# Scatter of routed rows and low half of the rotated queries and keys: their order on GpSimd

## The diff under test

In GpSimd's step the piece `scatter` (lag 7) moves one place up, ahead of `qk_low` (lag 0). Nothing else is changed.

```diff
                 at(i, p, 5, scaled, 1)
                 at(i, p, 3, q2_low)
                 at(i, p, 2, scaled, 0)
+                at(i, p, 7, scatter)
                 at(i, p, 0, qk_low)
-                at(i, p, 7, scatter)
                 at(i, p, 5, ln_rstd_of, 2)
                 at(i, p, 5, ln3_shift_of)
             run(pool, step)
```

## What the kernel has to compute

```python
x = x + self_attention(layernorm(x))          # 16 heads of 8, rope on q and k, causal
x = x + cross_attention(layernorm(x), ctx)    # 16 heads of 8
n = layernorm(x)
probs = softmax(n @ router_w); top1 = argmax(probs)   # 8 routes, 7 have an expert
routed = sum_e (top1 == e) * ((n @ up_w[e]) * silu(n @ gate_w[e])) @ down_w[e]
shared = ((n @ sup_w) * silu(n @ sgate_w)) @ sdown_w
out = x + 2 * probs[top1] * routed + shared
```

## Baseline

| | before |
|---|---|
| median of 3 runs | 1115.76 us (1115.01 to 1116.67) |
| the profiled execution's own time | 1107.31 us |
| its span | 1105.5 us |
| PE busy | 1031.6 us, 93% |
| PEld busy | 867.1 us, 78% |
| DVE busy | 862.1 us, 78% |
| ACT busy | 751.2 us, 68% |
| POOL busy | 628.5 us, 57% |
| chain that ended last | PE 84%, DMA 4%, issue 3%, SPq 3%, others 1% or less |
| granted clock of TensorE | 0.991 |

### One profiled run, no edit

The page is one execution under the profiler, slowest core; times in us unless marked ns, Lnnn a source line. Parts: engine busy times, 40 slices in busy tenths (PEclk is TensorE's granted clock), DMA queues, the critical chain, the costliest instruction groups (busy, mean ns, idle before and its releaser), DMA issues.

```text
span 1105.5 us, 49998 instructions
## 1 busy us (share of the span) xinstructions
PE 1031.6 (93%) x16240; PEld 867.1 (78%) x16241; DVE 862.1 (78%) x2853; ACT 751.2 (68%) x1557; POOL 628.5 (57%) x1488
## 2 busy tenths in 40 slices
PE   1779999999999999999999999999998899999996
PEld 0557887777777777777777777777787789999995
DVE  3348888888888888888888888888886557777774
ACT  0357778877788778887787877888775235555552
POOL 0345666666666666666666666666654214444443
PEclk9889999999999999999999999999999999999998
DMA  6122011100010001100101000110000032222220
GB/s 146 47 76 67 25 30 37 26 25 27 26 32 24 24 27 25 33 24 24 27 25 33 24 24 25 27 33 25 26 26 25 26 92 69 72 71 69 70 68 6
DMA packets 66662, 44.43 MB, mean 40 GB/s; under 512 B 24135, under 2 KB 61451, under 8 KB 66592
## 3 DMA queue, kind: packets, MB, share of 16 engines
q1 hardware_dynamic: 55424, 30.35, 10.8%
q0 software_dynamic: 5312, 12.18, 3.2%
q10 hardware_dynamic: 5856, 0.99, 0.5%
HBM read 23.96 MB, written 18.29 MB: 38 GB/s over the span
## 4 chain that ended last, share of the span: by engine, by line
PE 84%; DMA 4%; issue 3%; SPq 3%; ACT 1%; DVE 1%; ACTq 1%; POOL 1%; DVEq 0%; POOLq 0%
PE pv L1198 11%; PE scores L1383 6%; PE scores L1388 6%; PE ro L1400 5%; PE scores L1076 5%; PE scores L1247 5%; PE ro L1255 5%; PE pj L1221 5%; PE scores L1240 4%; PE scores L1110 4%; PE st L1311 4%; PE ro L1207 4%; PE ro L1231 3%; SPq L391 3%; PE scores L1093 3%
## 5 line engine op out<-in xcount | busy, mean ns | idle before, releaser
L991 ACT ACTIVATE arena<-scores 128x1024 f32<-128x1024 f32 (+1 forms) x256 | 261.5, 1021 | 80.5 <-PE scores L1110 61.5
L668 DVE TENSOR_REDUCE arena<-scores 128x8 f16<-128x1024 f32 (+1 forms) x256 | 252.4, 1006 | 24.2 <-PE scores L1102 22.5
L913 ACT ACTIVATE arena<-st 128x128 f16<-128x128 f16 (+2 forms) x256 | 153.3, 599 | 7.7 <-PE st L1311 3.9
L1198 PE MATMUL pv<-arena 128*32 128x128 f32 (+1 forms) x4096 | 140.1, 278 | 0.1
L448 POOL TENSOR_TENSOR arena<-arena,neg_half 128x1 f32<-128x1 f32 x192 | 106.4, 554 | 29.3 <-POOL arena L439 11.2
L1198 PEld LDWEIGHTS pv<-arena 128*32 128x32 f32 (+1 forms) x4096 | 105.3, 110 | 16.0 <-issue 4.6
L913 ACT ACTIVATE arena<-arena 128x512 f16<-128x512 f32 (+2 forms) x192 | 92.4, 482 | 16.4 <-DVE arena L709 10.5
L1076 PE MATMUL scores<-causal 32*128 32x128 bf16 x2048 | 94.5, 219 | 6.8 <-DMA arena<-arena 4.3
L1076 PEld LDWEIGHTS scores<-causal 32*128 32x128 bf16 x2048 | 59.5, 93 | 42.3 <-issue 33.0
L549 POOL DMA_INDIRECT out_dram<-x_tile x70 | 69.5, 993 | 38.4 <-POOL carried L548 26.1
L495 POOL TENSOR_TENSOR arena<-arena 128x128 f32<-128x128 f32 x128 | 52.1, 407 | 65.9 <-DVE arena L680 65.9
(11 more groups left out here) (175 smaller groups left out, 2725.9 us busy)
## 6 DMA issues: line engine op xcount, KB each, us to landing
x_tile<-xs SPq DMA_DIRECT2D x70, 129.0 KB, 2.1
arena<-arena SPq DMA_DIRECT2D x512, 4.0 KB
arena<-in_x_dram SPq DMA_DIRECT2D x64, 64.0 KB, 2.3
out_dram<-pay SPq DMA_DIRECT2D x64, 64.0 KB
arena<-in_ctx_dram SPq DMA_DIRECT2D x64, 38.5 KB
w_gate<-in_L_ffn_gate_w_dram SPq DMA_DIRECT2D x7, 256.0 KB, 2.9
w_up<-in_L_ffn_up_w_dram SPq DMA_DIRECT2D x7, 256.0 KB, 3.8
w_down<-in_L_ffn_down_w_dram SPq DMA_DIRECT2D x7, 256.0 KB, 3.8
```

Of the source, the lines that this page charges most:

```text
L668: v.tensor_reduce(nmax[:, n, :].rearrange("p (m r s) -> p r m s", r=2, s=SLOT)[:, u, :, 0:HG], pair(s)[:, :, 0:HG * keys].rearrange("p m ( ...
L913: return a.activation(to, of, ACT.Copy)
L991: a.activation(e32[0:rows, 2 * n + u, :], scores[0:rows, 1024 * s:1024 * (s + 1)], ACT.Exp).then_inc(sexp_done[n][u], 1)
L1198: last = t.matmul(pv[SLOT * j:SLOT * (j + 1), 0:2 * P].rearrange("p (c a y) -> p a c y", a=2, y=SLOT)[:, a], vals[0:rows, p, at0:at0 + SLO ...
```

## A guess before measuring

TensorE was taken to bound the kernel (84% of the chain that ended last); 0.06 us for each of 64 batches, about 4 us of added waiting, gave 1119.5 us, range 1111.5 to 1129 us.

## On the chip

Change in run time: +2.4%.

| | before | after |
|---|---|---|
| median, both kernels timed together, 10 runs each | 1115.44 us (1106.34 to 1118.51) | 1139.65 us (1136.7 to 1143.88) |
| ratio to before, 95% interval | | 1.024 [1.0208, 1.0273] |
| the profiled execution's own time | 1107.31 us | 1141.33 us |
| its span | 1105.5 us | 1139.5 us |
| chain that ended last | PE 84%, issue 3%, POOL 1% | PE 56%, POOL 15%, issue 13%, DVE 7% |

The change made the kernel slower by 24.2 us in the medians. (The ratios in this document are taken over all executions and differ a little from those of the medians.)

A forecast was written before the change was run, and what follows sets the result against it.

The forecast's parts named there:

- the price of the scatter: On GpSimd, from marker add's start to indirect DMA's end: 1.43 us, now ahead of the two subtractions making the low half.
- the loss per batch: TensorE's stop at the transposition, 0.2 us or 0 to 0.15 us by step, partly hidden: counted as 0.06 us per batch.
- the wait for the row: On GpSimd, the scatter's own wait for the row it needs; named as a further delay, without a size.
- How much was to spare: From the second subtraction's end to the transposition's weight load on TensorE: 1.23 us in one step, 1.52 us in another.
- The way to the other side: Shifted steps remove the output projection's wait for logits, 8.6 us in 44 steps; time near 1108 us; faster: chance 0.13.
- What hides: In about half the steps the output projection already waits 0.37 us for logits; a late transposition hides in that wait.
- The rivals: From the experiments, not the prediction: the early scatter itself costs, by its transfer or its issue's effect; no chance given.

The follow-up runs named there:

- additions of 256 columns: Kernel before, scatter in its old place, two additions of 256 columns on GpSimd ahead of the low half: 1107.82 us, ratio 0.9981.

## Afterwards

### Why the prediction was wrong

The forecast was 1119.5 us in a range of 1111.5 to 1129 us; measured were 1139.65 us. The direction was right and so was the mechanism: the scatter ahead holds back the low half of the rotated queries and keys, and TensorE, whose order is fixed, waits for it at the transposition. The main cause of the loss is this wait: 0.6 us of idle matmul time in each step (25.7 us in 43 waits from 300 to 850 us). The step that failed is the price of the scatter, 1.43 us, from which the lateness of the low half was taken; in its new place the scatter's piece holds GpSimd for 2.0 to 2.3 us. So the loss per batch, put at 0.06 us, was 0.44 us in the traces (a step of 13.04 us instead of 12.60).

- **How long the scatter holds GpSimd.** The prediction took 1.43 us from the trace before: the marker add (a small addition that the program issues ahead of the DMA), a gap of 0.16 us, 1.08 us of indirect DMA. In the new place 2.29 and 2.01 us pass, by turns, between GpSimd's last work ahead of the piece and the first subtraction. The gap between marker and DMA is 0.49 us instead of 0.16 to 0.21, in every step. In half of the steps there are 0.48 us more in which GpSimd waits for the row that the scatter sends (the shared expert's sum), and in the others 0.22 us until the marker. The prediction named the wait for the row and gave it no price. In the old order two subtractions of 0.43 us stood directly ahead of the marker. That these covered a preparation of the scatter, so that the price read there was that of a prepared one, is an inference; it fits the kernel in which only the waits and the marker went ahead, where the two subtractions stand between marker and DMA and the gap is 0.17 us.
- **How much was to spare.** The prediction had 1.23 to 1.52 us, read as the distance from the end of the second subtraction to the weight load that reads it. That was right: with plain additions of 1.41 us in the scatter's new place, and the scatter left behind, the kernel took 1107.82 us against 1106.52 (ratio 0.9981 [0.9946, 1.0016]), and of the three pieces that follow each other on TensorE (router, transposition, output projection of the self-attention) the last started 0.74 or 0.80 us after the first, where 0.74 is the shortest seen without an edit on TensorE: a delay of the forecast size costs 0.06 us in every second step.
- **The way to the other side.** The prediction allowed that the wait for the logits (the router's result, which VectorE copies away) might vanish with nothing else paid, and put the time then near 1108 us; its own row, 8.6 us in 44 steps, would be 12.5 us for 64 batches, near 1103. With the plain additions of 1.41 us this did happen: the output projection hardly waited for the logits any more (0.7 us in 2 waits from 300 to 850 us), and from the first scatter to the last it was 7.9 us less than before. The first scatter came 5.9 us later and the part behind the last one took 1.7 us more, so the whole did not become faster.
- **What hides.** The prediction let the late transposition hide in the wait of the output projection for the logits, and this too was right in kind. From the start of the router's matmul to the output projection there were 0.74 and 1.22 us by turns before, 0.98 on average; after the change 1.45. The wait for the low half takes the place of the wait for the logits (which is gone: VectorE waits for the router once in 550 us) and outlasts it by 0.2 us in one kind of step and by 0.7 in the other: 0.47 us per batch. All of the loss in the steady part of the loop is there: the rest of the step is 11.59 us in the changed kernel and 11.62 before.
- **The order on TensorE.** The Trainium skill, "TensorE: Matmul & The Clock Gate", section "The mechanism", says that matmuls start and end strictly in program order. The trace agrees: put ahead of the transposition, the key/value projection ran 0.25 us after the router's start, so its inputs were there; in the changed kernel, where it stands behind the waiting transposition, it starts 1.70 us after the router.
- **What GpSimd is held for.** The Trainium skill, "Perfetto Trace Analysis", section "DMA Instruction — SWDGE (GPSIMD)", says that the reported end of such an instruction is the end of the writing of descriptors, not that of the transfer. The trace agrees that the end is not the transfer's: the instruction lasts 1.08 us, the rows land a median of 2.9 us after the issue, and the next subtraction starts 0.04 us after the instruction's end. What GpSimd does in the 1.08 us no run here shows.
- **The rivals.** The early scatter might cost by its transfer, or by what its issue does to other engines. But with the scatter still early, and the key/value projection of the cross-attention put ahead of the transposition so that TensorE had work in the wait, the kernel took 1115.77 us, ratio 1.0049 instead of 1.024, and the wait for the low half fell from 25.7 to 3.1 us. (What the same edit is worth on the kernel before was not measured.) And the output projection starts 0.52 us after the end of the low half whether the scatter or a plain addition of 1.61 us made it late. So neither the early transfer nor the issue's effect on others is the main cause.
- **A half of the change that also costs.** With only the scatter's waits and its marker ahead of the low half the kernel took 1124.95 us (ratio 1.0134 [1.0076, 1.0192]), though the low half was in time. There the logits came late in every step instead of in every second one. Putting the transposition two pieces later cost 3.2% by itself (1147.07 us), about half of it because the transposition had filled the time of the logits' copy; with that edit the early scatter added nothing (1141.2 us).

Of the 34.0 us between the two traces 8.4 us are not the loop's steady loss: 3.9 us before the first scatter and 4.5 us in one step near the end of the loop, where TensorE's granted clock was 0.50 in the trace of the change and 1.00 in that of before. Open stays what makes the logits late, and whether the change has a part in that fall of the clock, which six of the eight kernels traced show and that of before does not.

### What to carry to other kernels

When a piece moves forward in an engine's queue, price it by what it costs when nothing stands ahead of it: its own waits and whatever the old neighbours may have covered, not only the busy time and the gap in the old trace. Compare that with the slack of what it now delays, and follow the slower engine's fixed order to the first piece that must wait. A wait that vanishes is not a gain by itself if a longer one takes its place in the same gap; a sum such as "step minus this gap" over several kernels shows whether all of the difference lies there. And split the difference of two traces by stretches, with the clock of each, before it is divided by the number of batches: here a single step held 4.5 us of it.

### What the runs showed of the hardware

The gap ahead of the indirect DMA on GpSimd is 0.16 to 0.21 us where two subtractions precede its marker add (before) or stand between marker and DMA (waits and marker ahead), and 0.49 us where GpSimd was idle for 0.22 or 0.48 us before the marker and the DMA follows it directly (after the change); over the whole run the idle time ahead of the DMA instruction is 13.5 us before and 31.5 us after the change, as the groups of instructions show (busy, mean ns, idle before):

```profile
L518 POOL DMA_INDIRECT xs<-pay,put x64 | 69.1, 1080 | 13.5 <-issue 13.5
```

```profile
L518 POOL DMA_INDIRECT xs<-pay,put x64 | 69.1, 1080 | 31.5 <-issue 31.5
```

More surprising is when the router's result reaches VectorE. Its copy starts 0.42 us after the router's start in some steps and 0.9 us in others, and this goes with the place of the indirect DMA. Where the DMA starts 0.95 us or more ahead of the router, or 0.27 us or more behind it, the copy starts at 0.42 to 0.47; where it starts 0.5 to 0.8 us ahead of it, the copy starts at 0.9 to 0.96, that is 1.4 to 1.7 us after the DMA's start. With the transposition moved behind the output projection and the scatter in its old place, the late copies of this kind started at 0.54 to 0.76 us. VectorE stands idle meanwhile. One such step of the kernel with only waits and marker ahead, on VectorE, where the DMA began at 422.20 and the router at 422.81:

```profile
422.52 0.69 DVE L781 TENSOR_TENSOR hidT<-half_hid,scores 128x512 f32<-128x512 f32 x1
423.76 0.17 DVE L725 COPY logits<-ro 128x8 f32<-128x8 f32 x1 [0.56 <-PE ro L1234]
```

It is a coincidence in time over several orders of the same pieces; what makes the copy start late was not isolated.

The same block of eight matmuls (line 1240, the shared expert's gate) took 1.16 us at a granted clock of 1.00 and 2.07 us at 0.50, in the trace of the change at 890.10 and 903.80 us. In the 61st step of the loop the trace of before and that with additions of 256 columns keep a clock of 1.00 and take 10.29 and 10.62 us; the six others fall to 0.50 there and take 14.78 to 16.28 us.
